# Attention over the height axis: probabilities split into f16 halves and transposed by DMA, scores from f32 q and k, attention product two steps later

## The chip, the core and the metric

The kernel runs on one core of one Trainium2 chip. The metric is the device time of that core in microseconds (us), from the first instruction to the last. Engines are named as in the profile: PE is TensorE, PEld its weight loads, DVE VectorE, ACT ScalarE, POOL GpSimd, SP SyncE, which here only issues DMAs.

## What is computed

The input x has 16 samples of 128 channels, height 256 and width 64. It is normalised in groups of 4 channels (mean and variance over a whole sample), goes through three 1x1 convolutions with relu (q, k, v), then for every sample and every w there is an attention over the height (256 queries, 256 keys, 128 channels), a last 1x1 convolution with relu, and x is added:

```python
q = relu(conv1x1(gn(x), wq, bq)); k = ...; v = ...
attn = softmax(einsum('bwhc,bwgc->bwhg', q, k) / sqrt(128), axis=-1)   # per (b, w): 256 x 256
out = einsum('bwhg,bwgc->bwhc', attn, v)
return x + relu(conv1x1(out, wfc, bfc))
```

Everything is f32. Where a matmul runs on f16 operands, an f32 value is written as a high and a low f16 half, and three products are summed (high x high, high x low, low x high).

## The kernel before

A sample (8 MB) lies whole in SBUF, in one of two buffers `x_sample0/1`. The work goes in steps: step i handles one pair of adjacent w, so 32 steps (`PAIRS`, position `p` in the sample) make a sample and 512 (`N`) make the kernel. Each engine has a function `step(i, ...)` whose code order is its order in the program; engines are joined by semaphores alone. Nothing schedules anything: the order of each engine is written by hand.

What one step i holds for pair i (or a pair near it):

- ACT normalises a later pair's columns into `xn` and rounds them to `x_hi`; POOL forms `x_lo = xn - x_hi`.
- PE makes q, k and v in PSUM from `x_hi`, `x_lo` and the weights' halves (nine 512-column f16 matmuls), ACT and DVE evict them with bias and relu: `q32` (ACT), `k32` and `v32` (DVE). ACT rounds q and k to `q_hi`, `k_hi`; POOL forms `q_lo`, `k_lo`.
- PE makes fv = v x wfc in f32 (`vf_ps<-wT,v`, L268), which ACT and DVE split into `fv_hi`, `fv_lo`. v and fv share one PSUM bank, `vf_ps`.
- PE makes the scores `s_ps` (twelve 256-column f16 matmuls). DVE takes the row maxima, ACT the exponentials with their sums (`probs_w`, one tile for each w), DVE the reciprocals (`rsum_w`), POOL multiplies (`probs_w<-probs_w,rsum_w`, L381).
- One step later PE transposes the f32 probabilities, eight 128x128 blocks, into PSUM (`t_ps`, two banks, L234). ACT rounds them to `pT_hi` (L302), DVE subtracts for `pT_lo` (L493), and at the end of that same PE step the attention product `u_ps` is formed (twelve 256-column f16 matmuls). DVE adds the bias, takes the relu and writes the result over the pair's columns of the sample buffer (L474).

The output: after a sample's last pair, POOL adds x into the buffer with accumulating DMAs of 1 MB (eight chunks, one a step, at p = 2 to 9 of the next sample). SP waits for each chunk's add, stores it, waits for the store, and loads that chunk of the sample after next into its place. DVE measures the loaded sample (`bn_stats`, 32 pieces, L417) from p = 7 on, for the next normalisation. SP has nothing else to do, and no engine but DVE (through the loads) waits for it within a sample:

```python
for c in range(CHUNKS):
    sp.wait_ge(x_added[c], (s + 1) * 16)
    store(s, buf, c)
    load(s + 2, buf, c)        # waits for stored[c] first
```

Of the kernel before, what the change touches and what calls it, by code (L numbers as in the profile page):

```python
# [30 lines left out]
LEAD = 3  # L31
GROUPS = 32
EPS = 1e-5


def build(nc, x, wq, bq, wk, bk, wv, bv, wfc, bfc, out):
# [17 lines left out]
    with ExitStack() as ctx:  # L54
# [16 lines left out]
        q_hi = [sb(f"q_hi{n}", [C, PAIR, H], F16) for n in range(2)]  # L71
        q_lo = [sb(f"q_lo{n}", [C, PAIR, H], F16) for n in range(2)]
        k_hi = [sb(f"k_hi{n}", [C, PAIR, H], F16) for n in range(2)]
        k_lo = [sb(f"k_lo{n}", [C, PAIR, H], F16) for n in range(2)]
# [5 lines left out]
        pT_hi, pT_lo = (sb(name, [128, PAIR, HALVES, H], F16) for name in ("pT_hi", "pT_lo"))  # L80
# [24 lines left out]
        q_ps, k_ps, vf_ps, u_ps = bank("q_ps"), bank("k_ps"), bank("vf_ps"), bank("u_ps")  # L105
        q_hw, k_hw, v_hw = (t[:, :].rearrange("c (h w) -> c h w", w=PAIR) for t in (q_ps, k_ps, vf_ps))
        q_wh, k_wh, v_wh = (t[:, :].rearrange("c (h w) -> c w h", w=PAIR) for t in (q_ps, k_ps, vf_ps))
# [3 lines left out]
        t_ps = ctx.enter_context(nc.psum_tensor("t_ps", [128, PAIR, HALVES, H], F32))  # L111

# [12 lines left out]
        q_hi_done, q_lo_done, k_hi_done, k_lo_done = sem("q_hi_done"), sem("q_lo_done"), sem("k_hi_done"), sem("k_lo_done")  # L125
# [5 lines left out]
        t_in_psum = sem("t_in_psum")  # L131
        pT_hi_done, pT_lo_done = sem("pT_hi_done"), sem("pT_lo_done")
# [7 lines left out]
        def live(j):  # L140

            return not isinstance(j, int) or 0 <= j < N

# [31 lines left out]
        def _(sp):  # L175
# [16 lines left out]
            def load(s, buf, c):  # L192

                sp.wait_ge(stored[c], (s - 1) * 16)
# [10 lines left out]
            for c in range(CHUNKS):  # L205
                sp.wait_ge(x_added[c], (B - 1) * 16)
                store(B - 2, 0, c)
# [7 lines left out]
        def _(pe):  # L215
# [9 lines left out]
            def step(i, par):  # L225
                nxt = 1 - par
                if live(i - 1):

                    wait(pe, pT_lo_done, i - 1)
                    for w in range(PAIR):  # L230
                        wait(pe, probs_done[w], i)
                        for a in range(HALVES):
                            for b in range(HALVES):
                                last = nc.tensor.transpose(t_ps[:, w, b, a * 128:(a + 1) * 128],  # L234
                                                           probs[nxt][w][:, a, b * 128:(b + 1) * 128], ident[:, :])
                    last.then_inc(t_in_psum, 1)
                if live(i):

                    wait(pe, q_lo_done, i + 1)
                    wait(pe, k_lo_done, i + 1)  # L240
                    for w in range(PAIR):
                        wait(pe, exp_done[w], i)
                        for a in range(HALVES):
                            rows = slice(a * 128, (a + 1) * 128)
                            last = product(s_ps[w][:, a * H:(a + 1) * H],
                                           [(q_hi[par][:, w, rows], k_hi[par][:, w, :]),
                                            (q_hi[par][:, w, rows], k_lo[par][:, w, :]),
                                            (q_lo[par][:, w, rows], k_hi[par][:, w, :])])
                        last.then_inc(s_in_psum[w], 1)
                if live(i + 2):  # L250

                    wait(pe, x_lo_done, i + 3)
                    if not live(i):
                        wait(pe, v32_done, i + 2)
                    wait(pe, fv_lo_done, i + 1)
                    product(v_hw, qkv_passes(2, par)).then_inc(v_in_psum, 1)
                    wait(pe, q32_done, i + 2)
                    product(q_hw, qkv_passes(0, par)).then_inc(q_in_psum, 1)
                    wait(pe, k32_done, i + 2)
                    product(k_hw, qkv_passes(1, par)).then_inc(k_in_psum, 1)  # L260
                if live(i + 1):

                    wait(pe, v32_done, min(i + 3, N) if isinstance(i, int) else i + 3)
                    if not live(i + 2):
                        wait(pe, fv_lo_done, i + 1)
                    for t in range(PAIR * HALVES):
                        w, tok = t // HALVES, slice(t % HALVES * 128, (t % HALVES + 1) * 128)
                        last = nc.tensor.matmul(vf_ps[:, t * C:(t + 1) * C], v32[nxt][:, w, tok], wT[:, 3, :],  # L268
                                                start=True, stop=True)
                    last.then_inc(fv_in_psum, 1)  # L270
                if live(i - 1):

                    wait(pe, fv_lo_done, i)
                    wait(pe, y_done, i - 1)
                    wait(pe, pT_lo_done, i)
# [292 lines left out]
```

## Time and profile before

| | |
|---|---|
| three runs | 3497.75, 3503.32, 3504.47 us (median 3503.32) |
| the profiled execution's own time | 3500.32 us |
| its span in the profile | 3498.5 us |
| granted TensorE clock, mean | 0.996 |
| busy: PE, DVE, ACT, POOL | 3339.7, 3142.1, 3234.7, 2900.0 us |
| DMA moved | 395.54 MB, mean 113 GB/s |

The span is the time between the first and the last record; what lies around it is 1.8 us. Busy is the time in which an engine had an instruction running; matmuls overlap by pipelining, so the start-to-start distance in the timeline, and not the duration of one, tells what a matmul costs. The DMA share is the mean over the core's 16 DMA engines of the time in which they had a packet.

### The profile page before, as it was taken

To read this page: it belongs to the slowest core of one execution; us is meant where nothing else is said; L and a number is where in the kernel's file an instruction comes from. 1 tells how busy PE (TensorE), PEld (TensorE's weight loads), DVE (VectorE), ACT (ScalarE), POOL (GpSimd) and SP (SyncE) were. 2 spreads that over 40 slices of the span, in tenths; PEclk is the share of its full clock that TensorE was granted. 3 is DMA by queue.
4 is the path that set the end of the run, shared out by engine and by line. 5 is a ranking of instruction groups with operands and counts; after the bars stand their busy time and mean duration, and the time that the engine had idled before them with its cause. 6 is when DMAs were issued, how large, how long until landed. Compare 5 with 4: busy or idle time off the path is not lost.

```text
span 3498.5 us, 80655 instructions
## 1 busy us (share of the span) xinstructions
PE 3339.7 (95%) x25092; PEld 2597.2 (74%) x25092; DVE 3142.1 (90%) x5380; ACT 3234.7 (92%) x7682; POOL 2900.0 (83%) x2718
## 2 busy tenths in 40 slices
PE   5999999999999999999999999999999999999996
PEld 4777777777777777777777777777777777777774
DVE  6998989899898998989989899898999989899885
ACT  5999999999999999999999999999999999999995
POOL 4888888888988888888888888888888888888874
PEclk9999999999999999999999999999999999999998
DMA  4007236081550906418073270723608155090602
GB/s 196 0 0 207 82 93 195 1 234 55 123 165 10 251 28 153 135 36 253 0 185 103 65 223 0 210 78 94 195 0 235 53 124 165 12 251 25 161 31 96
DMA packets 55413, 395.54 MB, mean 113 GB/s; under 512 B 6656, under 2 KB 7168, under 8 KB 7168
## 3 DMA queue, kind: packets, MB, share of 16 engines
q1 hardware_dynamic: 38016, 268.72, 21.5%
q0 software_dynamic: 17280, 125.84, 18.1%
q14 instruction: 114, 0.93, 0.1%
q8 instruction: 3, 0.05, 0.0%
HBM read 260.31 MB, written 134.22 MB: 113 GB/s over the span
## 4 chain that ended last, share of the span: by engine, by line
PE 65%; DMA 20%; DVE 6%; issue 4%; ACT 2%; POOL 1%; SPq 0%; ACTq 0%; DVEq 0%; POOLq 0%
PE u_ps L218 16%; DMA out_x<-x_sample 12%; PE s_ps L218 11%; PE vf_ps L268 9%; PE t_ps L234 9%; DMA x_sample<-in_x 7%; PE vf_ps L218 7%; PE k_ps L218 7%; PE q_ps L218 7%; DVE fv_lo L477 1%; DVE pieces L417 1%; ACT probs_w L320 1%; DVE pT_lo L493 1%; DVE u_ps L469 1%; ACT xn L312 0%
## 5 line engine op out<-in xcount | busy, mean ns | idle before, releaser
L381 POOL TENSOR_TENSOR probs_w<-probs_w,rsum_w 128x512 f32<-128x512 f32 x1024 | 1064.6, 1040 | 527.8 <-DVE rsum_w L459 514.3
L320 ACT ACTIVATE probs_w<-s_ps,negmax_w 128x256 f32<-128x256 f32 x2048 | 937.5, 473 | 47.2 <-DVE negmax_w L482 47.0
L482 DVE TENSOR_REDUCE negmax_w<-s_ps 128x2 f32<-128x512 f32 x1024 | 684.0, 690 | 29.5 <-PE s_ps L218 2.2
L302 ACT ACTIVATE pT_hi<-t_ps 128x1024 f16<-128x1024 f32 x512 | 523.8, 1023 | 123.9 <-PE t_ps L234 123.9
L373 POOL TENSOR_TENSOR q_lo<-q,q_hi 128x512 f16<-128x512 f32 x512 | 628.4, 1227 | 3.0 <-ACT q_hi L334 2.9
L376 POOL TENSOR_TENSOR k_lo<-k,k_hi 128x512 f16<-128x512 f32 x512 | 627.3, 1225 | 0.2 <-ACT k_hi L336 0.2
L493 DVE TENSOR_TENSOR pT_lo<-t_ps,pT_hi 128x1024 f16<-128x1024 f32 x512 | 616.4, 1204 | 0.7 <-ACT pT_hi L302 0.7
L218 PE MATMUL u_ps<-pT_hi,fv_hi 128*128 128x256 f16 x2048 | 557.2, 272 | 44.1 <-DVE pT_lo L493 7.4
L387 POOL TENSOR_TENSOR x_lo<-xn,x_hi 128x512 f16<-128x512 f32 x512 | 596.0, 1164 | 2.1 <-ACT x_hi L326 2.1
L268 PEld LDWEIGHTS vf_ps<-wT,v 128*128 128x128 f32 x4096 | 537.0, 191 | 74.6 <-DVE v L487 11.5
L218 PE MATMUL u_ps<-pT_lo,fv_hi 128*128 128x256 f16 x2048 | 558.6, 273 | 0.0
L218 PE MATMUL s_ps<-k_hi,q_lo 128*128 128x256 f16 x2048 | 558.2, 273 | 0.0
L218 PE MATMUL s_ps<-k_hi,q_hi 128*128 128x256 f16 x2048 | 558.2, 273 | 0.0
L218 PE MATMUL s_ps<-k_lo,q_hi 128*128 128x256 f16 x2048 | 558.2, 273 | 0.0
L218 PE MATMUL u_ps<-pT_hi,fv_lo 128*128 128x256 f16 x2048 | 558.1, 273 | 0.0
L268 PE MATMUL vf_ps<-wT,v 128*128 128x128 f32 x4096 | 539.8, 275 | 0.1
L234 PE MATMUL t_ps<-ident,probs_w 128*128 128x128 f32 x4096 | 531.3, 273 | 0.3 <-POOL probs_w L381 0.3
L474 DVE TENSOR_SCALAR x_sample<-u_ps,b_raw 128x512 f32<-128x512 f32 x480 | 357.0, 744 | 178.4 <-PE u_ps L218 164.2
L234 PEld LDWEIGHTS t_ps<-ident,probs_w 128*128 128x128 f32 x4096 | 464.1, 141 | 6.5 <-POOL probs_w L381 0.6
L312 ACT ACTIVATE xn<-x_sample,shift,rstd 128x512 f32 (+1 forms) x512 | 422.8, 826 | 26.4 <-POOL shift L359 26.4
L320 ACT ACTIVATION_READ_ACCUMULATOR probs_w<-s_ps,negmax_w 128x1 f32 x2048 | 425.5, 208 | 0.0
L487 DVE TENSOR_SCALAR v<-vf_ps,b_raw 128x512 f32<-128x512 f32 x512 | 383.8, 750 | 5.8 <-PE vf_ps L218 5.8
(63 smaller groups left out, 6482.5 us busy)
## 6 DMA issues: line engine op xcount, KB each, us to landing
x_sample<-in_x SPq DMA_DIRECT2D x128, 1024.0 KB, 6.4
out_x<-x_sample SPq DMA_DIRECT2D x128, 1024.0 KB, 8.5
x_sample<-in_x POOLq DMA_DIRECT2D x120, 1024.0 KB, 11.6
w_raw<-in_L_conv_wq SPq DMA_DIRECT2D x1, 64.0 KB, 4.5
w_raw<-in_L_conv_wk SPq DMA_DIRECT2D x1, 64.0 KB, 4.2
w_raw<-in_L_conv_wv SPq DMA_DIRECT2D x1, 64.0 KB, 4.0
w_raw<-in_L_conv_wfc SPq DMA_DIRECT2D x1, 64.0 KB, 3.7
b_raw<-in_L_conv_bq SPq DMA_DIRECT2D x1, 0.5 KB, 3.4
```

Source lines behind the costliest of these rows:

```text
L218: last = nc.tensor.matmul(psum, stationary, moving, start=(n == 0), stop=(n == len(pairs) - 1))
L234: last = nc.tensor.transpose(t_ps[:, w, b, a * 128:(a + 1) * 128], probs[nxt][w][:, a, b * 128:(b + 1) * 128], ident[:, :])
L268: last = nc.tensor.matmul(vf_ps[:, t * C:(t + 1) * C], v32[nxt][:, w, tok], wT[:, 3, :], start=True, stop=True)
L302: nc.scalar.activation(pT_hi[:, :, :, :].rearrange("p w b h -> p (w b h)"), t_ps[:, :, :, :].rearrange("p w b h -> p (w b h)"), ACT.Copy). ...
L312: nc.scalar.activation(xn[nxt][:, :, :], Xhw[xb][:, :, bass.ds(col, PAIR)], ACT.Identity, bias=shift[xb][:, :], scale=rstd[xb][:, :]).then ...
L320: last = nc.scalar.activation(probs[par][w][:, a, :], s_ps[w][:, a * H:(a + 1) * H], ACT.Exp, bias=negmax[w][:, a:a + 1], accum_out=sums[w ...
L373: nc.gpsimd.tensor_tensor(q_lo[nxt][:, :, :], q32[:, :, :], q_hi[nxt][:, :, :], ALU.subtract).then_inc(q_lo_done, 1)
L376: nc.gpsimd.tensor_tensor(k_lo[nxt][:, :, :], k32[:, :, :], k_hi[nxt][:, :, :], ALU.subtract).then_inc(k_lo_done, 1)
L381: nc.gpsimd.tensor_tensor(probs[par][w][:, :, :], probs[par][w][:, :, :], rsum[w][:, :].rearrange("p (a o) -> p a o", o=1).to_broadcast([1 ...
L387: nc.gpsimd.tensor_tensor(x_lo[nxt][:, :, :], xn[nxt][:, :, :], x_hi[nxt][:, :, :], ALU.subtract).then_inc(x_lo_done, 1)
L482: nc.vector.tensor_reduce(negmax[w][:, :], s_ps[w][:, :].rearrange("p (a g) -> p a g", g=H), AX.X, ALU.max, negate=True).then_inc(max_done ...
L493: nc.vector.tensor_tensor(pT_lo[:, :, :, :].rearrange("p w b h -> p (w b h)"), t_ps[:, :, :, :].rearrange("p w b h -> p (w b h)"), pT_hi[: ...
```

## The change

- The probabilities are split before they are transposed: ACT rounds each `probs_w` to f16 into `p16[par][:, 0]` (`high_half`), POOL subtracts into `p16[par][:, 1]` (`low_half`).
- SP then transposes each half with a DMA, SBUF to SBUF, 128x1024 f16 (256 KB), into `pT[par]`, which now has two buffers. The transposes through PE, their two PSUM banks, ACT's `pT_hi` and DVE's `pT_lo` are gone.
- The scores are formed from f32 `q32` and `k32`, four 256-column f32 matmuls instead of twelve f16 ones. `q_hi`, `k_hi` (ACT) and `q_lo`, `k_lo` (POOL) are gone.
- The attention product of pair i is formed in PE's step i + 2 instead of i + 1, and waits for both transfers. v and fv have a PSUM bank each.
- SP's stores and loads of 1 MB are placed by hand between the transfers: adds at p = 3 to 10 (`ADD`), stores at p = 6 to 13 (`STORE`), loads at p = 8 to 15 (`LOAD`), each behind its wait on SP. DVE measures in 16 steps from p = 10 instead of 18 from p = 7.

The core of the diff:

```diff
-LEAD = 3
+LEAD = 2
+ADD, STORE, LOAD = 3, 6, 8
...
+        def transposes(i, par):
+            return 8 * (i - par) + 16
...
-            with sp.Fori(0, B - 3, 2) as s0:
-                for buf in range(2):
-                    s = s0 + buf
-                    for c in range(CHUNKS):
-                        sp.wait_ge(x_added[c], (s + 1) * 16)
-                        store(s, buf, c)
-                        load(s + 2, buf, c)
...
+            def hold(semaphore, value):
+                wait(sp, semaphore, value)
+                sp.sem_inc(turn, 1)
+
+            def step(i, par, buf, p, s):
+                nxt = 1 - par
+                if live(i - 1):
+
+                    hold(u_in_psum, i - 2)
+                    hold(p_hi_done, 2 * i)
+                    sp.dma_start_transpose(transposed(pT[nxt][:, 0, :, :, :, :]),
+                                           blocks(p16[nxt][:, 0, :, :, :])).then_inc(pT_hi_in[nxt], 16)
+                    hold(p_lo_done, 2 * i)
+                    sp.dma_start_transpose(transposed(pT[nxt][:, 1, :, :, :, :]),
+                                           blocks(p16[nxt][:, 1, :, :, :])).then_inc(pT_lo_in[nxt], 16)
...
+                if STORE <= p < STORE + CHUNKS:
+                    hold(x_added[p - STORE], s * 16)
+                    store(s - 1, 1 - buf, p - STORE)
+                if LOAD <= p < LOAD + CHUNKS and not (isinstance(s, int) and s == B - 1):
+                    hold(stored[p - LOAD], s * 16)
+                    load(s + 1, 1 - buf, p - LOAD)
```

PE's step, whole, and the two new functions on ACT and POOL:

```python
            def step(i, par):                                   # PE, after
                nxt = 1 - par
                if live(i):
                    wait(pe, q32_done, i + 1)
                    wait(pe, k32_done, i + 1)
                    for w in range(PAIR):
                        wait(pe, exp_done[w], i)
                        for a in range(HALVES):
                            last = nc.tensor.matmul(s_ps[w][:, a * H:(a + 1) * H], q32[:, w, a * 128:(a + 1) * 128],
                                                    k32[:, w, :], start=True, stop=True)
                        last.then_inc(s_in_psum[w], 1)
                if live(i + 1):
                    wait(pe, x_lo_done, i + 2)
                    wait(pe, q32_done, i + 1)
                    product(q_hw, qkv_passes(0, nxt)).then_inc(q_in_psum, 1)
                    wait(pe, k32_done, i + 1)
                    product(k_hw, qkv_passes(1, nxt)).then_inc(k_in_psum, 1)
                if live(i - 1):
                    wait(pe, v32_done, i)
                    wait(pe, fv_lo_done, i - 1)
                    ...                                         # four f32 matmuls into fv_ps
                if live(i + 1):
                    wait(pe, v32_done, i + 1)
                    product(v_hw, qkv_passes(2, nxt)).then_inc(v_in_psum, 1)
                if live(i - 2):
                    wait(pe, fv_lo_done, i - 1)
                    wait(pe, y_done, i - 2)
                    wait(pe, pT_hi_in[par], transposes(i - 2, par))
                    wait(pe, pT_lo_in[par], transposes(i - 2, par))
                    ...                                         # twelve f16 matmuls into u_ps

            def high_half(i, par, w):                           # ACT
                wait(act, probs_done[w], i + 1)
                wait(act, pT_hi_in[par], transposes(i - 2, par))
                nc.scalar.activation(p16[par][:, 0, w, :, :], probs[par][w][:, :, :], ACT.Copy).then_inc(p_hi_done, 1)

            def low_half(i, par, w):                            # POOL
                wait(pool, p_hi_done, 2 * i + w + 1)
                wait(pool, pT_lo_in[par], transposes(i - 2, par))
                nc.gpsimd.tensor_tensor(p16[par][:, 1, w, :, :], probs[par][w][:, :, :], p16[par][:, 0, w, :, :],
                                        ALU.subtract).then_inc(p_lo_done, 1)
```

On PE, at the turn of the loop's two steps, before: the end of one product, the eight transposes of probabilities, and the first of the four groups of three score matmuls.

```order
L218 MATMUL u_ps<-pT_lo,fv_hi 128x256
L154 UNCONDITIONAL_BRANCH
L154 ISA
L234 MATMUL t_ps<-ident,probs_w 128x128 x8
L147 REGISTER_ALU
L218 MATMUL s_ps<-k_hi,q_hi 128x256
L218 MATMUL s_ps<-k_lo,q_hi 128x256
L218 MATMUL s_ps<-k_hi,q_lo 128x256
```

The same place after the change: the end of one product, then the four f32 score matmuls at once.

```order
L246 MATMUL u_ps<-pT,fv_hi 128x256
L262 MATMUL s_ps<-k,q 128x256 x4
L151 REGISTER_ALU
L246 MATMUL q_ps<-x_hi,wT_hi 128x512
L246 MATMUL q_ps<-x_hi,wT_lo 128x512
L246 MATMUL q_ps<-x_lo,wT_hi 128x512
L246 MATMUL k_ps<-x_hi,wT_hi 128x512
L246 MATMUL k_ps<-x_hi,wT_lo 128x512
L246 MATMUL k_ps<-x_lo,wT_hi 128x512
L278 MATMUL fv_ps<-wT,v_0 128x128 x4
L246 MATMUL v_ps<-x_hi,wT_hi 128x512
```

The row of eight transposes is gone, twelve score rows became four, and v moved behind fv.

On SP, at the top of the loop over samples, before: a store and a load of 1 MB in turn.

```order
L198 UNCONDITIONAL_BRANCH
L198 ISA
L189 ISA
L189 DMA out_x<-x_sample 128x2048
L195 ISA
L195 DMA x_sample<-in_x 128x2048
```

On SP after, at p = 8 of a sample (ISA rows are waits): the two transfers of the pair before, then a store, then a load, then the next pair's two transfers.

```order
L151 ISA
L216 DMA_TRANSPOSE pT<-p_1 128x8x128
L219 DMA_TRANSPOSE pT<-p_1 128x8x128
L193 ISA
L193 DMA out_x<-x_sample 128x2048
L197 ISA
L197 DMA x_sample<-in_x 128x2048
L151 ISA
L216 DMA_TRANSPOSE pT<-p_0 128x8x128
L219 DMA_TRANSPOSE pT<-p_0 128x8x128
```

The transfers that PE waits for now stand in one in-order queue with the stores and loads, and with SP's waits for them.

## Rows read from the trace of the kernel before

**Rows 1.** The page: busy by engine, DMA queues with their share of 16 engines.

```profile
PE 3339.7 (95%) x25092; PEld 2597.2 (74%) x25092; DVE 3142.1 (90%) x5380; ACT 3234.7 (92%) x7682; POOL 2900.0 (83%) x2718
DMA  4007236081550906418073270723608155090602
q1 hardware_dynamic: 38016, 268.72, 21.5%
q0 software_dynamic: 17280, 125.84, 18.1%
```

**Rows 2.** Waits over the whole span: us in total, times, longest.

```profile
DVE x_sample L474 <- PE u_ps L218: 164.2, 205, 0.9
...
PE vf_ps L218 <- DVE fv_lo L477: 54.3, 66, 1.8
```

**Rows 3.** Timeline of one step on PE: start, duration, engine, line.

```profile
1702.29 0.27 PE L218 MATMUL u_ps<-pT_hi,fv_hi 128*128 128x256 f16 x1
...
1703.59 1.04 PE L234 MATMUL t_ps<-ident,probs_w 128*128 128x128 f32 x8
...
1704.47 0.27 PE L218 MATMUL s_ps<-k_hi,q_hi 128*128 128x256 f16 x1
...
1705.78 0.38 PE L218 MATMUL vf_ps<-x_hi,wT_hi 128*128 128x512 f16 x1
...
1707.72 1.05 PE L268 MATMUL vf_ps<-wT,v 128*128 128x128 f32 x8
...
1708.85 0.27 PE L218 MATMUL u_ps<-pT_hi,fv_hi 128*128 128x256 f16 x1
```

**Rows 4.** Groups by line: count, busy us, mean ns, idle before.

```profile
L302 ACT ACTIVATE pT_hi<-t_ps 128x1024 f16<-128x1024 f32 x512 | 523.8, 1023 | 123.9 <-PE t_ps L234 123.9
...
L373 POOL TENSOR_TENSOR q_lo<-q,q_hi 128x512 f16<-128x512 f32 x512 | 628.4, 1227 | 3.0 <-ACT q_hi L334 2.9
L376 POOL TENSOR_TENSOR k_lo<-k,k_hi 128x512 f16<-128x512 f32 x512 | 627.3, 1225 | 0.2 <-ACT k_hi L336 0.2
L493 DVE TENSOR_TENSOR pT_lo<-t_ps,pT_hi 128x1024 f16<-128x1024 f32 x512 | 616.4, 1204 | 0.7 <-ACT pT_hi L302 0.7
...
L326 ACT ACTIVATE x_hi<-xn 128x512 f16<-128x512 f32 x512 | 329.2, 643 | 0.1
L417 DVE BATCH_NORM_STATS2 pieces<-x_sample 128x6 f32<-128x512 f32 x512 | 328.6, 681 | 40.0 <-DMA x_sample<-in_x 40.0
L334 ACT ACTIVATE q_hi<-q 128x512 f16<-128x512 f32 x512 | 323.0, 631 | 16.3
L336 ACT ACTIVATE k_hi<-k 128x512 f16<-128x512 f32 x512 | 314.4, 614 | 0.7 <-DVE k L502 0.7
```

**Rows 5.** The chain of waits: one add per sample, two samples in a row.

```profile
703.54 7.92 DMA x_sample<-in_x
...
916.44 7.96 DMA x_sample<-in_x
```

**Rows 6.** Two-step windows: us, busy by engine, clock, DMA share, GB/s.

```profile
1578.72:1591.84 13.12, 12.96 (x100) 10.15 (x98) 11.89 (x21) 12.59 (x31) 12.61 (x14) 1.00 1.01 278
1591.84:1604.96 13.12, 12.96 (x100) 10.16 (x98) 11.76 (x21) 12.59 (x31) 12.61 (x14) 1.00 1.03 261
...
1670.56:1683.68 13.12, 12.97 (x101) 10.16 (x98) 12.58 (x22) 12.59 (x31) 10.86 (x11) 1.00 0.00 1
```

**Rows 7.** DMA issues: count, KB each, median us from issue to landing.

```profile
x_sample<-in_x SPq DMA_DIRECT2D x128, 1024.0 KB, 6.4
out_x<-x_sample SPq DMA_DIRECT2D x128, 1024.0 KB, 8.5
x_sample<-in_x POOLq DMA_DIRECT2D x120, 1024.0 KB, 11.6
...
w_raw<-in_L_conv_wq SPq DMA_DIRECT2D x1, 64.0 KB, 4.5
...
b_raw<-in_L_conv_bq SPq DMA_DIRECT2D x1, 0.5 KB, 3.4
```

More of the change, by code:

```diff
@@ L79, in build @@
         probs = [[sb(f"probs{n}_w{w}", [128, HALVES, H]) for w in range(PAIR)] for n in range(2)]
-        pT_hi, pT_lo = (sb(name, [128, PAIR, HALVES, H], F16) for name in ("pT_hi", "pT_lo"))
+        p16 = [sb(f"p16_{n}", [128, 2, PAIR, HALVES, H], F16) for n in range(2)]
+        pT = [sb(f"pT{n}", [128, 2, PAIR, HALVES, HALVES, 128], F16) for n in range(2)]
         negmax = [sb(f"negmax_w{w}", [128, HALVES]) for w in range(PAIR)]
@@ L192, in load, with blocks, transposed, sample @@
             def load(s, buf, c):
-                sp.wait_ge(stored[c], (s - 1) * 16)
                 sp.dma_start(X[buf][:, c * CHUNK:(c + 1) * CHUNK],
                              x_dram[s, :, c * CHUNK:(c + 1) * CHUNK]).then_inc(loaded[buf][c], 16)
-            with sp.Fori(0, B - 3, 2) as s0:
-                for buf in range(2):
-                    s = s0 + buf
-                    for c in range(CHUNKS):
-                        sp.wait_ge(x_added[c], (s + 1) * 16)
-                        store(s, buf, c)
-                        load(s + 2, buf, c)
-            for c in range(CHUNKS):
-                sp.wait_ge(x_added[c], (B - 1) * 16)
-                store(B - 2, 0, c)
+            def blocks(tile):
+                return tile.rearrange("p w a h -> p (w a h)")
+            def transposed(tile):
+                return tile.rearrange("p w a b h -> p (w a b) h")
+            def hold(semaphore, value):
[11 more added lines that the diff above has]
+                                           blocks(p16[nxt][:, 1, :, :, :])).then_inc(pT_lo_in[nxt], 16)
+                if isinstance(s, int) and (s == 0 or s == B):
+                    return
+                if STORE <= p < STORE + CHUNKS:
[4 more added lines that the diff above has]
+                    load(s + 1, 1 - buf, p - LOAD)
+            def sample(s, buf, loads):
+                for p in range(PAIRS):
+                    step(s * PAIRS + p, p % 2, buf, p, s)
+            samples(sp, step, sample, N)
             sp.wait_ge(y_done, N)
@@ L276, in step @@
                     for w in range(PAIR):
                         last = product(u_ps[:, w * H:(w + 1) * H],
-                                       [(values[nxt][:, w * HALVES + b, :], pT[:, w, b, :]) for b in range(HALVES)
-                                        for values, pT in ((fv_hi, pT_hi), (fv_lo, pT_hi), (fv_hi, pT_lo))])
+                                       [(values[par][:, w * HALVES + b, :], pT[par][:, half, w, :, b, :])
+                                        for b in range(HALVES)
+                                        for values, half in ((fv_hi, 0), (fv_lo, 0), (fv_hi, 1))])
@@ L308, in step @@
+                if live(i - 1):
+                    high_half(i - 1, nxt, 1)
+                if live(i + 2):
+                    ahead = isinstance(p, int) and p + 2 >= PAIRS
+                    col = (p + 2 - PAIRS if ahead else p + 2) * PAIR
                     xb = 1 - buf if ahead else buf
-                    if isinstance(p, int) and p + LEAD in (0, PAIRS):
+                    if isinstance(p, int) and p + 2 in (0, PAIRS):
                         wait(act, shift_done, s + 2 if ahead else 1)
-                    wait(act, x_lo_done, i + 2)
@@ L410, in _ @@
             normaliser(0, 0)
-            samples(pool, step, sample, N - 1)
+            samples(pool, step, sample, N)
         @block.vector
@@ L503, in step, with statistics_of @@
+                if live(i - 1):
+                    wait(dve, fv_hi_done, i)
+                    nc.vector.tensor_tensor(fv_lo[nxt][:, :, :].rearrange("p t c -> p (t c)"), fv_ps[:, :],
+                                            fv_hi[nxt][:, :, :].rearrange("p t c -> p (t c)"),
+                                            ALU.subtract).then_inc(fv_lo_done, 1)
+                if statistic:
+                    statistic(s + 1, 1 - buf)
+            def statistics_of(measured, buf, loads):
                 for n in measured:
@@ L544, in _ @@
                 part(0, 0)
-            samples(dve, step, sample, N + 1)
+            samples(dve, step, sample, N + 2)
 _INS = ["x", "L0_conv_wq", "L0_conv_bq", "L0_conv_wk", "L0_conv_bk", "L0_conv_wv", "L0_conv_bv",
```

191 lines of the change are left out of this document (66 added, 125 removed).

## Prediction

> **What bounds the kernel now.** I read the page first: PE is busy 95% of the span and the other three computing engines 83 to 92% [rows 1]. That is too even to name a bound, so I took one step from the timeline, on PE, by the distance between starts [rows 3]. From the product at 1702.29 to the next at 1708.85 is 6.56 us, and PE never stands: product 1.30 (to 1703.59), transposes 0.88 (to 1704.47), scores 1.31 (to 1705.78), v, q and k 1.94 (to 1707.72), fv 1.13. 32 such steps are 209.9 us. The chain of waits shows the same add of successive samples 212.9 us apart [rows 5], so 3.0 us a sample is lost elsewhere; the waits say where: PE waits 54.3 us in all for DVE's `fv_lo` [rows 2], in the steps in which DVE also measures. PE sets the pace.
>
> Next the DMAs. Their share swings in the page's slices between 0 and 9 [rows 1]. Two-step windows show why: from 1578.72 to 1604.96, while adds, stores and loads run together, the 16 engines are full, share 1.01 and 1.03 at 278 and 261 GB/s, and 65 us later they do nothing at all [rows 6]. The time comes from the queues: the adds' queue has 18.1% of the span, 633 us for 120 adds, 5.28 us each; the other has 21.5%, 752 us for 256 stores and loads of 1 MB, 2.94 us each [rows 1]. So a sample needs 8 x 5.28 + 16 x 2.94 = 89.2 us of all 16 engines, in one burst. Today that costs nothing, as only DVE's measurement waits for it (40.0 us in all, L417 [rows 4]).
>
> **The change, part by part.**
>
> PE loses the transposes, 0.88 us. The scores: 128 f32 columns took 0.88 / 8 = 0.11 us in the transposes, as long as 256 f16 columns (1.31 / 12 = 0.11), so an f32 column costs double. An f32 matmul shows as two passes (fv: 8 rows for 4 matmuls). Four f32 matmuls of 256 columns are 8 passes of 0.22 = 1.74 us against 1.31. Bounds: if passes went by fv's distance (1.13 / 8 = 0.14) without growing with columns, 1.13; if that doubled with the columns, 2.26. I take 1.74, from the row whose passes lie closest. The rest stays. A PE step: 6.56 - 0.88 - 1.31 + 1.74 = 6.11 us (5.5 to 6.6), 195.6 us a sample.
>
> The others must fit in 6.11 us. ACT: 3234.7 / 512 = 6.32, minus `pT_hi` 1.02, `q_hi` 0.63, `k_hi` 0.61, plus two halves of the probabilities at `x_hi`'s 0.64, both 128x512: 5.34. POOL: 5.66, minus 1.23 and 1.23, plus two `low_half` of the same shape: 5.66. DVE: 6.14, minus `pT_lo` 1.20: 4.94; this holds one `bn_stats` (0.68) a step, and where two run, 5.62 [rows 1, 4]. All fit, and DVE, which was late in its measuring steps (32 pieces in 18 steps: 6.14 + 0.78 x 0.68 = 6.67 against 6.56), is not late any more: the 3.0 us a sample go too. Gain: (212.9 - 195.6) x 16 = 277 us.
>
> The score loop has room as well: scores 1.74, maximum of the second w 0.7, its two exponentials 1.1, `q32` 0.7, then the next scores, about 4.3 with hand-over, below 6.11. The product one step later costs one step at the end, 6 us.
>
> The transfers: two of 256 KB a step. No row shows a DMA transpose. Lower bound: the rate of a plain 1 MB transfer, 2.94 / 4 = 0.73 us of all engines. Upper bound: small weight loads, 64 KB landed in 4.5 us where 0.5 KB took 3.4, so 1.1 us per 64 KB and 4.4 for 256 KB [rows 7]. I take 1.0 us, near the lower end, because source and destination rows are contiguous 2 KB in SBUF with no HBM behind them, and above it, because the data is cut into 256-byte rows. This is my choice, and it carries most of the sum. The Trainium skill ("DMA: Bandwidth & Descriptors", Latency and other measured facts) gives 261 GB/s for a DMA transpose with a non-contiguous middle dimension and 350 to 400 for a contiguous one; by that, as an estimate, 1.0 and 0.7 us. No run here shows it.
>
> In a quiet step this is hidden: the low half is issued about 2 us into step i and read some 4.8 us into step i + 1, 8.9 us later, and takes 3.4 (landing of the smallest load) + 1.0. In the burst it is not. The 13 steps from p = 3 to 15 last 13 x 6.11 = 79.4 us. They now hold adds 42.2, stores and loads 47.0, and transposes 13 x 2 x 1.0 = 26: 115.2 us of work. SP is one in-order queue: a store waits for its add, a load for its store, and the transposes stand behind both. So DMA lateness reaches PE. What it may be late before PE stands: 8.9 - 4.4 = 4.5 us for the transfer, and 3 x 6.11 - 11.6 = 6.7 us between an add's issue and SP's wait for it; I count both, 11. The stall is 115.2 - 79.4 - 11 = 25 us a sample, mostly at p = 8 to 10, where an add, a store and a load are due in one step (5.28 + 5.88 + 2 = 13.2 us of work in 6.11). It comes in 14 samples, 347 us; the last, with stores but no loads, about 8, the first none.
>
> **Sum**, against the profiled execution's 3500 us (its span 3498.5; the median of the runs is 3503): 3500 - 277 + 347 + 8 + 6 = 3584, call it **3585 us**, 2.3% slower. The engines' gain is given back in the DMA burst.
>
> **The rivals.**
>
> *Forecast*: stalls in the burst, with 0.8 to 1.7 us a transfer. Each 0.1 us changes the sum by 13 x 2 x 0.1 x 14.5 = 38 us: 3510 to 3850. Chance 0.38.
>
> *Transposes at the copy rate* (0.73 us): work 108.2, stall 18 a sample; 3500 - 277 + 250 + 6 + 6 = 3485. Break-even is at 0.77. With a little more slack than I count, 3440 to 3510. Chance 0.16, a third of it within the bound of no change. For it: 2 KB rows. Against: 256-byte pieces.
>
> *The burst is absorbed*, the case on the other side: transfers ride between the stores and loads, PE keeps 6.11 us nearly everywhere. 3500 - 277 + 6 = 3229 without a stall; with up to 12 us a sample, 3400. It needs lateness of three steps to pass without PE noticing, or adds that leave the engines room. For it: the last stores and loads may slip past p = 15, where the engines are idle [rows 6], and only their effect on the queue ahead of the transposes counts. Against: share 1.01 and 1.03 today, with one store or load at a time beside the adds [rows 6]. The price decides at 18 us of stall a sample. Chance 0.27.
>
> *The transposes bind by themselves*. From 1.7 us a transfer the burst alone costs over 43 us a sample (3850 and up); from 3.05 us two do not fit into a step of 6.11, and every step pays. At 4.4 us a step is 8.8 us, 512 x 8.8 = 4506, and the 89.2 us of HBM work a sample come on top: some 5850 us. For it: nothing in the trace shows what a transpose costs. Against: nothing but size. Chance 0.19, of which 0.07 for every step. The Trainium skill ("VectorE: DVE Perf Modes", The three transpose paths) gives 1309 ns for a 128x128 transpose by DMA and 390 by TensorE; taken one after the other, sixteen blocks would be an estimated 20.9 us a step, far out in this case. This rule speaks against the change; the trace shows only that 128x128 on PE takes 0.11.
>
> **The numbers.** What a measurement of this kernel can tell from no change is about 0.2%, 7 us. Faster: 0.27 + 0.12 = 0.39. Within: 0.06. Slower: 0.55. The range holds 8 in 10 if it leaves out transfers above 1.8 us (0.16) and the very best of the absorbed case (0.04): 3250 to 3880. It has both signs in it; the forecast's own range is 3510 to 3850.
>
> **What the profile after would show.** PE's quiet steps (p = 17 to 31) at 6.11 us between products: right on PE. Scores at 0.22 a pass: right on f32; 0.14 or 0.28 moves the sum by -300 or +270 us. The queue's share divided by 1024 transfers is 1.0 us, if its packets are listed apart. At p = 8 to 10 steps of 10 to 15 us, in which PE's `u_ps` waits for the DMA of `pT`, and SP before it for `x_added` or `stored`: right on the burst. No such steps, and the absorbed case holds. Product waits in quiet steps too: the transposes bind. Wrong in another way: if POOL or ACT sets the quiet step, because the DMAs slow POOL's two-source work or `high_half` comes late for `low_half`; then the quiet step is 6.3 to 6.6 and all cases move up by 100 to 250 us. If PE's granted clock, 1.00 in [rows 6], falls after it stood, the slow steps are longer than their DMA work.

## The result and the profile after

The changed kernel takes 4117.52 us (median of four runs, 4092.52 to 4133.92) against 3502.45 us: a ratio of 1.175, 95% interval 1.169 to 1.182. It was forecast at 3585 us, 2.3% slower, with a range of 3250 to 3880; it is 17.5% slower.

The page of the changed kernel, the lines that answer to [rows 1], with the granted clock:

```profile
PE 3188.2 (78%) x18948; PEld 2361.5 (58%) x18948; DVE 2635.3 (64%) x4868; ACT 2804.6 (69%) x7170; POOL 2885.9 (71%) x2718
...
PEclk9988989889798897987988979899799897999988
DMA  7489496896969959699598695986969959698685
...
q1 hardware_dynamic: 1119360, 537.28, 61.3%
q0 software_dynamic: 17280, 125.84, 19.6%
```

All engines are less busy in share; in us PE, DVE and ACT lost work and POOL hardly any (14 us). The time went into standing. The waits over the span say for what (sum in us, count, longest), where [rows 2] had small entries:

```profile
DVE x_sample L492 <- PE u_ps L246: 820.4, 129, 34.1
PE u_ps L246 <- DMA pT<-p: 787.5, 129, 32.7
...
POOL p L385 <- DMA pT<-p: 653.9, 104, 32.1
```

PE stands 787.5 us for the transposing transfers, 129 times in 512 steps, once for 32.7 us. POOL's wait is the same lateness: `low_half` may not overwrite what is still being sent.

The other steps are quiet. The timeline of one on PE, to hold beside [rows 3] (product, scores, q, fv, v):

```profile
1993.21 0.27 PE L246 MATMUL u_ps<-pT,fv_hi 128*128 128x256 f16 x1
...
1994.52 1.89 PE L262 MATMUL s_ps<-k,q 128*128 128x256 f32 x8
1996.25 0.38 PE L246 MATMUL q_ps<-x_hi,wT_hi 128*128 128x512 f16 x1
...
1997.54 0.72 PE L278 MATMUL fv_ps<-wT,v 128*128 128x128 f32 x5
```

Scores take 1.73 us (to 1996.25), as worked out (1.74). fv takes 0.89 (in the step before it: 1991.67 to 1992.56), where [rows 3] gave 1.13. So 0.24 us of what I had called fv was a gap ahead of the product, and it is gone. A quiet step is 5.87 us, not 6.11.

By the starts of the products in the timeline, a sample takes 257.4 us on average (samples 2 to 14). 32 quiet steps are 187.8. The steps at p = 28 to 31, in which DVE forms the next sample's statistics, take 6.3, 7.8, 6.2 and 6.8 us, 3.6 more. The remaining 66.0 us I call the burst (0.7 of it lies at p = 1, in the kernel without adds below as well): the steps at p = 5 to 10 take 10.0, 13.2, 12.2, 17.7, 12.7 and 23.0 us, those at p = 11 to 15 about 8.

What happens there is seen in windows of 6 us, which answer to [rows 6]. The first of the four lies near the start of the burst; in the other three adds and transposes are under way together. The columns after the length are PE, PEld, DVE, ACT and POOL, then the granted clock as a share of 2.4 GHz, the DMA share and GB/s.

```profile
1788.00:1794.00 6.00, 3.51 (x21) 2.10 (x19) 3.84 (x8) 5.50 (x14) 6.00 (x6) 1.00 1.05 203
...
1806.00:1812.00 6.00, 0.00 (x0) 0.00 (x0) 0.00 (x0) 0.00 (x0) 0.00 (x0) 0.50 1.75 46
1812.00:1818.00 6.00, 4.93 (x23) 3.65 (x24) 1.87 (x3) 0.42 (x2) 4.18 (x4) 0.69 1.72 38
...
1836.00:1842.00 6.00, 0.00 (x0) 0.00 (x0) 0.00 (x0) 0.17 (x1) 0.00 (x0) 0.50 1.24 102
```

The same view of a quiet step:

```profile
1988.00:1994.00 6.00, 6.00 (x41) 4.59 (x39) 5.49 (x11) 5.63 (x15) 5.55 (x6) 1.00 0.46 89
```

In a quiet step two transfers have the 16 engines for 46% of 6 us, 2.8 us or 1.4 us each, and hide. In those three windows the engines are "full" (a share over 1: more packet time than the 16 engines have, so packets overlap) and move 38 to 102 GB/s, where adds, stores and loads together moved 261 to 278 before [rows 6]. That is not work, it is waiting with the engines held. (Other windows of the same burst move 190 to 370 GB/s, so this comes in stretches.) PE's granted clock goes to 0.50, its level of 1.2 GHz, after it has stood.

The stretch around the second and third window has neither a store nor a load in flight. SP issues the sample's first store at 1828.91. POOL issued one add at 1797.92, which took 38.8 us to land, and the next at 1816.32; from 1803 on only these and transposes are in flight. So adds and transposes alone are enough to bring the engines nearly to a stop (start, duration, from the timelines of POOL and SP):

```profile
1797.92 0.86 POOL L378 DMA_DIRECT2D x_sample<-in_x  x1
...
1828.91 2.76 SPq L193 DMA_DIRECT2D out_x<-x_sample  x1
```

The chain that ended last, over the same time (start, us, what), shows SP in it:

```profile
1784.59 9.87 DMA pT<-p
...
1796.98 8.06 SPq L216
...
1805.15 23.40 SPq L219
```

These are the issues themselves. A transpose's issue keeps SP for 1.23 us when nothing is in the way, up to 27.4 us here, as the groups of SP's instructions give it:

```profile
L216 SPq DMA_TRANSPOSE pT<-p x512: 1231/1233/22622, 46.9 to 4059.9; - x171
L219 SPq DMA_TRANSPOSE pT<-p x512: 1230/1232/27425, 48.5 to 4061.5; - x171
```

(count: shortest, median and longest ns.) The landing answers to [rows 7]: 3.1 us in the median, 44.8 at most.

### The profile page after: what moved, and what is told of

It reads as the page before. It is cut to its first block, busy times and chain, and to the rows that moved or that the text cites. A ratio compares the mean times of both kernels' runs of the same rounds, so it can differ in the third digit from the quotient of the medians.

```text
span 4090.5 us, 73152 instructions
## 1 busy us (share of the span) xinstructions
PE 3188.2 (78%) x18948; PEld 2361.5 (58%) x18948; DVE 2635.3 (64%) x4868; ACT 2804.6 (69%) x7170; POOL 2885.9 (71%) x2718
## 3 DMA queue, kind: packets, MB, share of 16 engines
q1 hardware_dynamic: 1119360, 537.28, 61.3%
q0 software_dynamic: 17280, 125.84, 19.6%
## 4 chain that ended last, share of the span: by engine, by line
PE 29%; SPq 29%; DMA 13%; issue 10%; POOL 8%; ACT 6%; DVE 4%; POOLq 0%; ACTq 0%; DVEq 0%
SPq L216 13%; DMA pT<-p 12%; SPq L219 12%; PE s_ps L262 9%; PE u_ps L246 7%; PE fv_ps L278 4%; PE q_ps L246 3%; PE k_ps L246 3%; PE v_ps L246 3%; POOL probs_w L407 3%; ACT probs_w L336 3%; POOL p L385 2%; SPq L193 2%; POOL x_lo L397 2%; ACT p L312 1%
## 5 line engine op out<-in xcount | busy, mean ns | idle before, releaser
L385 POOL TENSOR_TENSOR p<-probs_w,p 128x512 f16<-128x512 f32 x1024 | 1168.7, 1167 | 739.4 <-DMA pT<-p 653.9
L246 PE MATMUL u_ps<-pT,fv_hi 128*128 128x256 f16 x4096 | 821.9, 288 | 795.5 <-DMA pT<-p 787.5
L262 PE MATMUL s_ps<-k,q 128*128 128x256 f32 x4096 | 1046.3, 401 | 45.1 <-ACT q L342 44.3
L246 PEld LDWEIGHTS u_ps<-pT,fv_hi 128*128 128x128 f16 x4096 | 419.5, 102 | 970.1 <-issue 760.3
L312 ACT ACTIVATE p<-probs_w 128x512 f16<-128x512 f32 x1024 | 633.2, 639 | 418.8 <-DMA pT<-p 324.2
L262 PEld LDWEIGHTS s_ps<-k,q 128*128 128x128 f32 x4096 | 793.6, 204 | 170.1 <-ACT q L342 62.6
L246 PE MATMUL u_ps<-pT,fv_lo 128*128 128x256 f16 x2048 | 590.4, 288 | 0.0
L278 PEld LDWEIGHTS fv_ps<-wT,v 128*128 128x128 f32 x4096 | 537.7, 191 | 75.7 <-issue 2.3
L278 PE MATMUL fv_ps<-wT,v 128*128 128x128 f32 x4096 | 539.8, 275 | 2.0 <-DVE fv_lo L515 2.0
L325 ACT ACTIVATE xn<-x_sample,shift,rstd 128x512 f32 (+1 forms) x512 | 422.2, 825 | 26.4 <-POOL shift L373 26.4
L504 DVE TENSOR_SCALAR k<-k_ps,b_raw 128x512 f32<-128x512 f32 x512 | 384.3, 751 | 24.6 <-PE k_ps L246 16.4
```

Source lines behind the costliest of these rows:

```text
L246: last = nc.tensor.matmul(psum, stationary, moving, start=(n == 0), stop=(n == len(pairs) - 1))
L262: last = nc.tensor.matmul(s_ps[w][:, a * H:(a + 1) * H], q32[:, w, a * 128:(a + 1) * 128], k32[:, w, :], start=True, stop=True)
L278: last = nc.tensor.matmul(fv_ps[:, t * C:(t + 1) * C], v32[nxt][:, w, tok], wT[:, 3, :], start=True, stop=True)
L312: nc.scalar.activation(p16[par][:, 0, w, :, :], probs[par][w][:, :, :], ACT.Copy).then_inc(p_hi_done, 1)
L325: nc.scalar.activation(xn[par][:, :, :], Xhw[xb][:, :, bass.ds(col, PAIR)], ACT.Identity, bias=shift[xb][:, :], scale=rstd[xb][:, :]).then ...
L385: nc.gpsimd.tensor_tensor(p16[par][:, 1, w, :, :], probs[par][w][:, :, :], p16[par][:, 0, w, :, :], ALU.subtract).then_inc(p_lo_done, 1)
```

## The experiments

Four theories stood beside each other. **W**: only total DMA work and SP's order count, as the prediction had it. **S**: any traffic in small pieces disturbs the adds. **I**: a transpose and an accumulating add in flight together hold each other up beyond their work. **Q**: two queues in flight do, whatever the second carries.

For each kernel I give the engine time of one transposing transfer and of one add, from the queue's shares: a queue's share x span, in the hardware queue less 256 stores and loads at 2.94 us each as before, divided by 1024 or 120. For the changed kernel: (0.613 x 4090.5 - 753) / 1024 = 1.71 us, and 0.196 x 4090.5 / 120 = 6.68 us an add, against 5.28 before. (Summed by packet size in the traces instead, a transposing transfer comes out within 0.04 us of the figures given here.)

The 1.71 us is a mean over all 1024 transfers, and most of them are in quiet steps. Some 13 x 2 x 14.5 = 377 go out in the burst; if the others cost the 1.39 us that the kernel without adds shows below, these cost (1.71 x 1024 - 647 x 1.39) / 377 = 2.3 us. The packets of 256 bytes say the same: 1.35 us a transfer in the steps p = 20 to 30, and 2.24 in p = 3 to 15.

**Plain copies in the place of transposes.**

```diff
-                    sp.dma_start_transpose(transposed(pT[nxt][:, 0, ...]), blocks(p16[nxt][:, 0, ...]))
+                    sp.dma_start(transposed(pT[nxt][:, 0, ...])[:, :, 0:128], pieces(p16[nxt][:, 0, ...]))
# the low half likewise; pT's rows lie 144 elements apart, so each piece is 256 bytes
```

> The two transposes of a step are replaced by two plain DMA copies of the same 256 KB in the same 256-byte pieces (the copy leaves the probabilities untransposed, so the product is of other data). Queues, waits, adds, stores and loads stay. Theory I (an accumulating add and a DMA transpose in flight together hold each other up beyond their work): the steps of 12 to 25 us at p = 5 to 10 shrink to what the work asks, 33 us of stall a sample instead of 66, 3550 to 3700 us. Theory S (any traffic in 256-byte packets in SP's queue beside the adds does that): no change, 4000 to 4200 us. Theory W (only total DMA work counts, as in the prediction): the copy costs the same 18 ns a packet, so no change either, about 4090.

Measured: 3654.66 us, ratio 1.043 (1.039 to 1.047). The page's rows of the two queues:

```profile
q1 hardware_dynamic: 1102976, 537.22, 53.0%
q0 software_dynamic: 17280, 125.84, 17.5%
```

A copy costs (0.530 x 3649.1 - 753) / 1024 = 1.15 us, an add 5.32, as before the change. S falls: small pieces leave the adds alone. The time lies in the range given for I. A sample takes 226.8 us, so the burst costs 226.8 - 191.4 = 35.4 us (191.4 being the quiet steps and the 3.6). But the copy is also cheaper than a transpose, which the next control mends.

**Copies with the transposes' work.**

```diff
-                    sp.dma_start(... low half, 8 blocks)
+                    sp.dma_start(pT[nxt][:, 8:18, 0:128], pieces(p16[nxt])[:, 8:18, :])   # 10 blocks, 2 of zeros
```

> As the copies in 256-byte pieces (3655 us), but the low half's copy moves ten blocks instead of eight (two of them zeros into an unused place), so that a step's two copies have 1.18 + 1.47 = 2.65 us of engine time, against 2.7 us for two transposes in the kernel without adds. If a transpose meeting the adds costs more than its work, this control stays near the copies: 0.3 x 13 x 14.5 = 56 us more, 3690 to 3760 us. If the transposes' larger work explains the changed kernel, 3950 to 4150.

Measured: 3685.22 us, ratio 1.052 (1.050 to 1.054). The same rows:

```profile
q1 hardware_dynamic: 1234048, 570.77, 56.8%
q0 software_dynamic: 17280, 125.84, 17.1%
```

A step's two copies now cost (0.568 x 3686.4 - 753) / 512 = 2.62 us, the adds 5.25. (By packets, 2.70 us, against 2.75 for two transposes in the kernel without adds.) With nearly the work of transposes, the kernel is still 432 us faster than with transposes, and its longest wait for a transfer is 10.1 us, not 32.7 (sum, count and longest in the waits):

```profile
PE u_ps L247 <- DMA pT<-p: 422.0, 117, 10.1
```

A sample takes 229.4 us, the burst 229.4 - 191.4 = 38.0. So of the changed kernel's 66.0 us in the burst, 38 are work and order, and 28 appear only when the transfers are transposes. (A copy's issue is also shorter, 0.59 us on SP against 1.23. That alone is not the 28: the stretch at 38 to 46 GB/s above is engines held, and the next kernel has the same issues and loses little.)

**No adds.**

```diff
-                    add_x(s - 1, 1 - buf, p - ADD)
-                    hold(x_added[p - STORE], s * 16)
+                    hold(y_done, s * PAIRS)
```

> The accumulating adds are left out (x is not added for all samples but the last; stores wait for the last product of the sample instead). Quiet steps stay at 5.87 us. Theories I, S and W agree that the burst then holds 47 us of stores and loads and 13 x 2 x 1.2 us of transposes in 76 us, so that PE stands for less than 5 us a sample: 3150 to 3300 us. If SP's in-order waits alone (a load behind its store, the transposes behind both) made the stalls, they stay: over 3600 us.

Measured: 3277.82 us, ratio 0.935 (0.933 to 0.938). The page's row of the queue:

```profile
q1 hardware_dynamic: 1119360, 537.28, 66.5%
```

In the waits (sum, count, longest):

```profile
PE u_ps L246 <- DMA pT<-p: 101.2, 60, 2.8
```

A transpose costs (0.665 x 3274.5 - 753) / 1024 = 1.39 us and no wait is longer than 2.8 us: SP's in-order waits alone do not make the stalls. The burst still costs 201.4 - 191.4 = 10.0 us, twice what I expected. At p = 8 to 13 a store, a load and two transposes (5.88 + 2.78 = 8.7 us of work) are due in 5.87, 17 us too much in six steps; PE's steps are long, at 8.0 us, from p = 12 to 15, when some 7 us of slack are used up. That part can be work alone.

**The adds as plain loads.**

```diff
                 nc.gpsimd.dma_start(X[buf][:, c * CHUNK:(c + 1) * CHUNK], x_dram[s, :, c * CHUNK:(c + 1) * CHUNK],
-                                    accum_op=ALU.add).then_inc(x_added[c], 16)
+                                    ).then_inc(x_added[c], 16)
```

> The adds become plain loads of the same 1 MB from the same POOL queue (they overwrite the result instead of adding x to it). A packet costs 309 ns instead of 629, so the work falls by 8 x 2.4 = 19 us a sample. Theory W: stall 66 - 19 = 47 us a sample, about 3820 us. Theory I, where it is the accumulation that collides with transposes: single steps over 12 us disappear, stall under 15 us, 3250 to 3400 us. If it is the software queue as such, packets keep reading 600 ns and more beside transposes and the steps of 15 to 30 us stay: over 3800 us.

Measured: 3620.98 us, ratio 1.033 (1.019 to 1.048). Neither number was met. The same rows of the page:

```profile
q1 hardware_dynamic: 1119360, 537.28, 63.1%
q0 software_dynamic: 17280, 125.84, 12.0%
```

A software-queue load costs 0.120 x 3640.2 / 120 = 3.64 us beside transposes, against 2.94 for a load in the other queue, a transpose (0.631 x 3640.2 - 753) / 1024 = 1.51. The longest wait for a transfer is 20.3 us. The burst costs 226.4 - 191.4 = 35.0 us. So it is not accumulation alone: a plain transfer from the second queue meets the transposes too, less hard.

**The same loads from SP's queue.**

```diff
+                if ADD <= p < ADD + CHUNKS:                     # SP
+                    hold(y_done, s * PAIRS)
+                    sp.dma_start(X[1 - buf][...], x_dram[s - 1, ...]).then_inc(x_added[p - ADD], 16)
-                    add_x(s - 1, 1 - buf, p - ADD)              # POOL
```

> As e3 (plain 1 MB loads in the place of the adds, 3621 us), but the loads are issued from SP, at the same steps, in the queue of the stores, loads and transposes. The DMA work is the same. Theory Q (two queues in flight, one of them with transposes, hold each other up): packets go back to 309 ns and the stall falls from 38 us a sample to under 22: below 3400 us. Theory W (work and SP's order alone): 3560 to 3750 us, as the transposes stand behind one more transfer.

Measured: 3534.33 us, ratio 1.009 (1.007 to 1.011). Faster than from POOL's queue by 87 us with the same bytes (by 66 to 108, as the two runs from POOL were 3600 and 3642), though the transposes now stand behind one more transfer; the longest wait is 5.8 us instead of 20.3, by the waits:

```profile
PE u_ps L250 <- DMA pT<-p: 257.2, 103, 5.8
```

Neither range was met. Q holds in direction, not in size: the burst still costs 219.2 - 191.4 = 27.8 us, where I had asked for under 22; W's 3560 to 3750 us is missed by 26 us, in the other direction. The hardware queue's share is 73.5% of 3532.3 us.

**Adds, stores and loads at every second step.**

```diff
-ADD, STORE, LOAD = 3, 6, 8
+ADD, STORE, LOAD = 3, 6, 9          # each with (p - ADD) % 2 == 0 and so on
-                first, steps_measured = 10, 16
+                first, steps_measured = 12, 14
```

> Adds, stores and loads go at every second step (adds p = 3 to 17, stores 6 to 20, loads 9 to 23, measuring from 12 in 14 steps), nothing else changes. Theory W: the work of 119 us now has 21 steps or 123 us, no stall: 3150 to 3250 us. Theory I: each of the eight adds still meets transposes, and costs its 6 to 8 us: 3700 to 4000 us.

Measured: 3521.58 us (median of six, 3507.15 to 3572.23), ratio 1.006 (1.002 to 1.009). It gives back 596 us of the 615 that the change cost. Neither number was met. The burst costs 217.3 - 191.4 = 25.9 us. The queues' rows:

```profile
q1 hardware_dynamic: 1119360, 537.28, 62.5%
q0 software_dynamic: 17280, 125.84, 19.5%
```

A transpose costs (0.625 x 3514.1 - 753) / 1024 = 1.41 us, an add 0.195 x 3514.1 / 120 = 5.71: near to what they cost apart, 1.39 and 5.28. But W does not fall here, because its number was worked out wrongly. The 119 us of work counted the transposes of 13 steps; 21 steps have 21 x 2.78 = 58.4 us of them, so the work is 42.2 + 47.0 + 58.4 = 147.6 in 123.3 us, and nearly all of the excess is due at p = 9 to 17, where adds, stores and loads still coincide: 26.4 + 14.7 + 11.8 + 25.0 = 77.9 us in 52.8. After 11 us of slack W leaves 13 us a sample and not none. So at least half of the 25.9 can be work, and the step times do not tell how much of the meeting is left; the two prices say that it is little.

**As that, and SP waits for each add before the next transposes.**

```diff
+                if 0 <= p - 1 - ADD < 2 * CHUNKS and (p - 1 - ADD) % 2 == 0:
+                    hold(x_added[(p - 1 - ADD) // 2], s * 16)
```

> As the spread kernel (3522 us), but SP waits for each add to land before it issues the next step's transposes, so that add and transposes of later steps are not in flight together (the low half's transfer of the add's own step may be). Theory I (being in flight together is what costs): the transposes' engine time falls from 1.42 us each towards the 1.35 us of the kernel without adds, packets of over 1 us disappear, and what is left is a transfer 1 to 2 us late after each add: 3250 to 3450 us. Theory W (total work only): the wait adds idle time to the DMA engines, 3550 to 3750 us.

Measured: 3637.50 us, ratio 1.037 (1.033 to 1.041), slower than without the wait. The adds cost 0.193 x 3623.6 / 120 = 5.83 us, no less. The time lies in the range given for W and outside that for I. But the wait kept only one half away from the adds, as SP's issues of the two halves show (shortest, median and longest ns):

```profile
L218 SPq DMA_TRANSPOSE pT<-p x512: 1230/1236/2321, 47.3 to 3592.1; - x171
L221 SPq DMA_TRANSPOSE pT<-p x512: 1230/1270/11212, 48.9 to 3593.7; - x171
```

The high half's issue, first after the wait, is never held for more than 2.3 us (8.9 in the spread kernel), the low half's for up to 11.2 (9.6 there). An add is issued in the middle of a step, when the low half's transfer is on its way. So the run does not decide between the theories; a kernel in which no transpose is ever in flight beside an add was not made.

**Scores from f32 alone, on the kernel before.**

```diff
-   (q_hi, k_hi), (q_hi, k_lo), (q_lo, k_hi)            # three f16 matmuls for each half of s_ps[w]
+   last = nc.tensor.matmul(s_ps[w][...], q32[par][:, w, rows], k32[par][:, w, :], start=True, stop=True)
# q_hi, k_hi on ACT and q_lo, k_lo on POOL are gone; q32, k32 have two buffers
```

> One part alone, on the kernel before: scores from f32 q and k (two buffers each), without the halves of q and k; transposes through PE and everything else as before. If PE's row of work sets the pace, as the prediction has it, each step costs 1.74 - 1.31 = 0.42 us more: 6.98 us a step, 3500 + 215 = 3715 us (3680 to 3750), although ACT and POOL lose 1.2 and 2.4 us a step. If another engine set the pace before, the time stays at 3500 or falls.

Measured: 3586.30 us, ratio 1.023 (1.021 to 1.025). PE set the pace, as the prediction had it: the time rises although ACT and POOL lost work. But the price is 80 us (against 3506.19 us for the kernel before, measured beside it), not 215. The step is 6.85 us: 6.56 + 0.42 for the scores - 0.13 for the gap ahead of the product, which shrinks; and a sample is 219.3 us, 32 x 6.85 with nothing lost beside it, where the kernel before lost 3.0 by [rows 5].

**No adds by DMA, whole result.**

```diff
+                    nc.tensor.matmul(u_ps[:, :], b_row16[:, :], ones16[:, :], start=True, stop=False)
                     ...                                 # the twelve matmuls with start=False
-                        nc.vector.tensor_scalar(place, u_hw, b_raw[:, 3:4], 0.0, ALU.add, ALU.max)
+                    nc.vector.scalar_tensor_tensor(out=place, in0=u_hw, scalar=0.0, in1=place,
+                                                   op0=ALU.max, op1=ALU.add)
-ADD, STORE, LOAD = 3, 6, 8
+ADD, STORE, LOAD = 3, 3, 6                          # stores and loads every second step; no add is issued
```

> No adds by DMA at all, with the full result: the last bias enters the product's PSUM bank by one more 512-column f16 matmul (bias rows times ones), so that DVE can take the relu and add x in one instruction, max(u, 0) + x, in the place of the old one. Stores go at p = 3, 5, ... 17, loads at p = 6, 8, ... 20, measuring from p = 9. PE: 5.87 + 0.22 = 6.09 us a step. Without adds neither theory has a collision, and 47 us of stores and loads with 1.36 us a transposing transfer fit the 18 steps (96 of 110 us): 16 x (32 x 6.09 + 3.8) + 75 = 3254 us, 3230 to 3300. If SP's in-order waits alone held transposes back, steps over 8 us stay at p = 3 to 20 and the time is over 3400. If DVE's instruction with two inputs is much longer than 0.75 us, DVE sets 6.3 us or more a step: over 3330.

Measured: 3244.86 us, ratio 0.925 (0.924 to 0.927). Every step from p = 2 to 27 is 6.09 us. DVE's instruction costs 0.73 us, as little as the old one.

**The same, mended.** The bias rows are loaded first, and the statistics spread over four steps:

```diff
-                first, steps_measured = 9, 16
-                parts = dict(zip(range(25, 28), statistics))
+                first, steps_measured = 9, 15
+                parts = dict(zip(range(24, 28), statistics))    # group_means cut in two
```

> The kernel without adds by DMA (3245 us), with two things mended: the bias rows are loaded first, so that the start is not 18 us later than before, and the statistics of the next sample are spread over four steps (p = 24 to 27) with the normaliser at p = 29, so that the steps of 7.7 and 6.8 us at p = 28 and 30 go back to 6.09. 3245 - 17 - 16 x 2.4 = 3190 us (3185 to 3215). If those steps are long because of DVE's total work and not of its position, 3220 to 3230.

Measured: 3199.95 us (3199.47 to 3201.59), ratio 0.913 (0.912 to 0.915): 8.7% faster than the kernel before and 22% than the changed one. The page's row of the engines:

```profile
PE 3129.0 (98%) x19460; PEld 2339.7 (73%) x19460; DVE 2616.1 (82%) x4839; ACT 2794.7 (87%) x7170; POOL 2793.6 (87%) x2599
```

Its timeline on PE, a product and the scores after it:

```profile
2012.17 0.38 PE L297 MATMUL u_ps<-ones,b_row 128*128 128x512 f16 x1
...
2013.70 1.89 PE L268 MATMUL s_ps<-k,q 128*128 128x256 f32 x8
```

PE is busy 98%. The bias is the first row, the scores follow 1.53 us later, and the long steps at the end of a sample are one of 6.8 us instead of 7.7 and 6.8. So the transposes by DMA can pay; what they could not stand was their company. (The bias matmul and the add on DVE were not tried on the kernel before, so how much of the 8.7% is theirs is open.)

## Why the prediction was right and wrong

**Sign and place were right, the mechanism in part.** PE set the pace before (the scores alone cost time on it, although ACT and POOL lost work). The gain on PE came, and more: 5.87 us a step. The stall sits in the burst, waits for `pT`, and comes through SP's queue. The sign holds by this part alone: the control with copies, which has the work and the order but not the rest, is 5.2% slower. The place was right less closely: p = 8 to 10 hold 36 of the 66 us, and 18 more are lost at p = 5 to 7, where no load is due yet.

**The step that failed is the stall a sample**, work less window less 11 us of slack: 25 us forecast, 66.0 measured. It has two parts.

- *The price of a transfer.* I took 1.0 us, it is 1.39 without adds. The prediction's own formula with it, and with the shorter step: adds 42.2, stores and loads 47.0, transposes 13 x 2.78 = 36.1, less 13 x 5.87 = 76.3, less 11, is 38.0 us. The control with copies of nearly that work measured 38.0. That close an agreement is luck: the same formula gives nothing for the kernel without adds, which lost 10.0 us, and 19 (with 8 x 2.94 = 23.5 for the adds) for the one with all in one queue, which lost 27.8. It is good to some 10 us. So this step of the argument stood, with an input that was 0.4 us too small.
- *What the formula lacks.* It adds up work, as if the 16 engines, once full, got through it at the price that each transfer has alone. That did not hold. 28 us a sample are neither work nor order: they vanish when the transfers are copies of the same size (3685 us) and when there is no add (3278). They are the transposes' meeting with the adds of the second queue. Plain loads from that queue bring 35.0 - 27.8 = 7 us of it, the rest came only with accumulation. The rows before the change could not show it, as nothing then shared the engines with transposes; I took full engines for the worst case, and 38 GB/s at a share of 1.72 is far worse. No rival named this: *the transposes bind by themselves* ended in the right region (3850 and up) for another reason, since alone they bind nothing.

Two smaller terms were off, one each way. The step was 0.24 us shorter than worked out, because the timeline's distance from fv to the product held a gap; 512 x 0.24 = 123 us too slow. And I let all of DVE's lateness vanish: the statistics still cost 3.6 us a sample, 58 us. From the forecast: 3585 - 123 + 58 + 14.5 x (10.1 for the price + 3.1 for the shorter window) + 14 x 28 = 4103, against 4090 in the profile. The 28 is put in as measured, so this closes the account and proves nothing more.

The granted clock fell as the prediction's last sentence allowed. The mean is 0.903 against 0.996, and after a wait of 27 us the twelve matmuls of a product started at 1900.99 lie 0.21 us apart, not 0.11 (timeline of PE):

```profile
1900.99 0.37 PE L246 MATMUL u_ps<-pT,fv_hi 128*128 128x256 f16 x1 [27.38 <-DMA pT<-p]
...
1903.51 2.36 PE L262 MATMUL s_ps<-k,q 128*128 128x256 f32 x8
```

By these rows (q follows at 1905.71) the product and the scores take 2.5 + 2.2 us instead of 1.3 + 1.7, an estimated 1.7 us after such a wait. It is part of the 66; the control with copies has its share of it too, at a mean of 0.947. It was not measured apart.

The Trainium skill ("DMA: Bandwidth & Descriptors", Latency and other measured facts) gives 261 GB/s for a DMA transpose with a non-contiguous middle dimension and 350 to 400 for a contiguous one; the run without adds shows 262144 bytes in 1.39 us, 189 GB/s, less than either. The Trainium skill (the same page, Rules for kernel authors) says that a transpose next to ordinary DMAs needs nothing. That is about what the data come out as; for the time it does not hold here: 1.39 us without adds, 1.51 in the mean with plain loads from POOL's queue, 1.71 with adds and some 2.3 of these in the burst. And a transfer of eight 128x128 blocks lands in 3.1 us, so blocks do not go one after the other as in the prediction's estimate of 20.9 us a step.

What stays open: why the two meet so badly. The runs show that the second queue matters (87 us between the same loads from POOL and from SP) and that accumulation makes it worse (3621 us with plain loads, 4118 with adds, of which 8 x (5.28 - 2.94) x 15 = 281 us are work). That adds which follow each other closely are worst is likely and not shown: of the 596 us for spreading them up to 38 x 14.5 = 551 can be work and order, but an add fell from 6.68 to 5.71 us and a transpose from 1.71 to 1.41. Which resource they hold was not seen.

## What to carry to other kernels

When a transfer that an engine waits for joins a queue with bulk transfers, add up the work of all queues over the burst, not over the kernel: here the two queues' shares of 61.3 and 19.6% leave room over the whole kernel, while the burst holds 42.2 + 47.0 + 36.1 = 125 us of work in 13 x 5.87 = 76. Then measure the new kind of transfer beside each kind that is already in flight, since engines that read as full can move a seventh of what they moved before (38 against 261 GB/s). And look for the way to do without the bulk transfer before tuning its place: one more matmul of 0.22 us a step replaced 8 MB of accumulating DMA a sample.

## What was not expected of the hardware

- A DMA transpose of 128x1024 f16, SBUF to SBUF, has 1.39 us of the 16 engines and lands after 3.1 us; a plain copy in the same 256-byte pieces has 1.15 and lands after 2.9.
- Its issue keeps SP for 1.23 us (a copy's 0.59), and when the engines are held, for up to 27.4 us, with everything that SP has to issue behind it.
- In the burst, beside accumulating DMAs from POOL's queue, a transpose has some 2.3 us of the engines instead of 1.39 (1.71 in the mean over all), and an add 6.68 instead of 5.28; for tens of microseconds both nearly stop, with no store or load in flight.
- An f32 matmul of 256 columns takes two passes of 0.216 us, four of them 1.73 us, where twelve f16 ones take 1.31 [rows 3].
